# One program per engine for both phases, and another order of the last two heads

### Which function is being tuned?

```python
# x: (8, 512, 256); 16 heads, 192 query features (128 + 64 with rope), latent of 64
xn = layernorm(x)
q  = rmsnorm(xn @ q_a_w.T, q_a_ln) @ q_b_w.T
ckv, k_rope = split(xn @ kv_a_w.T)
k_nope, v = split(rmsnorm(ckv, kv_a_ln) @ kv_b_w.T)
s  = softmax(causal(q_full @ k_full.T * SCALING)) @ v  @ o_w.T
h  = gelu(einsum("becd,edf->becf", xn by expert, w1) + b1)      # 8 experts, 64 tokens each per row of the batch
z  = einsum("becf,efd->becd", h, w2) + b2
out = x + s * silu(z)
```

### What was edited?

The two phases hand back one function per engine, and one block calls both of them in turn; the waits that the end of the first block gave are written out. The causal mask is made by GpSimd in the front, VectorE waits for the stores of the tokens before its first probabilities, and TensorE and the loads wait for the front's own jobs by semaphore. The bias input lies in the tile `z`. In the front the statistics, root and normalisation of a quarter's second unit are made one step after those of the first, not four; the load of the first tokens moves ahead of the store of expert 4's result. At the end the last block of the last head's probabilities is turned in the same step as the other two, the last two heads are mixed in steps 514 and 515 (before: 517 and 521), each in a score bank of its own, the last pair is turned in step 517 (before: 524), and the addition of the last half's residual is VectorE's.

Most lines of the diff only change their indentation; without these, and cut to its core:

```diff
-BLOCK_STEPS = ((4, 5, 6), (4, 4, 5))
+BLOCK_STEPS = ((4, 5, 6), (4, 4, 4))
+LAST_MIX, LAST_TURN = (2, 3), 5
...
+            first = front(nc, own, ctx, bank, keep, ...)
...
+            then = attend(nc, own, ctx, bank, keep, xt_dram, z_dram, x, out)
+        with nc.Block() as block:
+            @block.tensor
+            def _(pe):
+                first["tensor"](pe)
+                then["tensor"](pe)
...
# front
-    b1_in = sb("b1_in", [EXPERTS * FT, P])
+    b1_in = z[0:EXPERTS * FT, 0, 0:P]
-    def norm_steps(back):
-        return {step_of["norm", (q, 0)] - back: q for q in range(HALVES, NORMS)}
-    STATS_AT, ROOT_AT, NORM_AT = norm_steps(4), norm_steps(3), norm_steps(2)
+    def norm_steps(first):
+        return {2 * FT * (q // HALVES - 1) + first + q % HALVES: q for q in range(HALVES, NORMS)}
+    STATS_AT, ROOT_AT, NORM_AT = norm_steps(3), norm_steps(4), norm_steps(5)
+    keep["tokens_stored"] = [(stored, 16 * 2 * KD * TILES // 2) for stored in s_xt]
+    keep["first_latents"] = s_work, number["latent", TILES - 1] + 1
+    keep["first_queries"] = [left(number["head_queries", j]) for j in range(GH)]
...
                 if e in (3, 4):
                     load_pair(e + 3)
+                if e == 4:
+                    load_first_tokens()
...
-                if e == 4:
-                    load_first_tokens()
...
# front, GpSimd, before its first step
+        pool.memset(mask[:], 0.0).then_inc(s_mask, 1)
+        pool.wait_ge(s_mask, 1)
+        pool.affine_select(out=mask[:, SEQ - P:], in_=mask[:, SEQ - P:], compare_op=ALU.is_ge, fill=NEG, base=0,
+                           pattern=[[-1, P]], channel_multiplier=1).then_inc(s_mask, 1)
...
# attend
         timed += [(UNITS * b + 2 * TILES * j + MIXED_TURN, ("mixedT", b, j)) for j in range(PAIRS)
+                  if (b, j) != (BATCH - 1, PAIRS - 1)]
+    timed.append((UNITS * BATCH + LAST_TURN, ("mixedT", BATCH - 1, PAIRS - 1)))
+    def mixing_at(s):
+        h = head_at(s, MIX)
+        if h is not None and h < BY_DMA:
+            return h
+        return BY_DMA + LAST_MIX.index(s - UNITS * BATCH) if s - UNITS * BATCH in LAST_MIX else None
+    def mix_home(h):
+        return mix_bank if h < BY_DMA else score_bank[h - BY_DMA]
...
# attend, SyncE
-                sp.wait_ge(s_result, 2 * BATCH - 1 + half)
+            sp.wait_ge(*((s_last, 1) if half else (s_result, 2 * BATCH - 1)))
...
# attend, GpSimd
-                if s % UNITS in OUT_STEPS and b > 0:
+            if s % UNITS in OUT_STEPS and b > 0 and s < STEPS - 1:
...
# attend, VectorE
-            dve.wait_ge(s_mask, 2)
+        dve.wait_ge(keep["s_mask_made"], 2)
+        for stored in keep["tokens_stored"]:
+            dve.wait_ge(*stored)
-                h = head_at(s, MIX + 1)
+            h = mixing_at(s - 1)
...
+                if (b, half) == (BATCH, 1):
+                    dve.wait_ge(s_out, 2 * b + half + 1)
+                    dve.wait_ge(s_residual, 32 * b)
+                    dve.tensor_tensor(gate[:, rows, :], gate[:, rows, :], aside[:, rows, :], ALU.add) \
+                        .then_inc(s_last, 1)
...
# attend, TensorE
-                    if t == 0 and ("queryT", b, (g, j)) in number:
-                        pe.wait_ge(*left(number["queryT", b, (g, j)]))
+                if t == 0:
+                    pe.wait_ge(*(left(number["queryT", b, (g, j)]) if b + g > 0 else keep["first_queries"][j]))
-                h = head_at(s, MIX)
+            h = mixing_at(s)
...
+                if h < BY_DMA:
                     pe.wait_ge(s_mix_free, h + 1)
+                else:
+                    pe.wait_ge(s_scores_free, 2 + UNITS * BATCH)
```

More of the change, by code:

```diff
@@ L166, in build, with _ @@
         with ExitStack() as own:
-            front(nc, own, bank, keep, x, q_a_w, q_a_ln, q_b_w, kv_a_w, kv_a_ln, kv_b_w, o_w, b1, w1, w2, b2, cos_t, sin_t,
-                  xt_dram, z_dram)
+            first = front(nc, own, ctx, bank, keep, x, q_a_w, q_a_ln, q_b_w, kv_a_w, kv_a_ln, kv_b_w, o_w, b1, w1, w2, b2, cos_t,
+                          sin_t, xt_dram, z_dram)
         with ExitStack() as own:
-            attend(nc, own, bank, keep, xt_dram, z_dram, x, out)
+            then = attend(nc, own, ctx, bank, keep, xt_dram, z_dram, x, out)
+        with nc.Block() as block:
+            @block.sync
+            def _(sp):
+                first["sync"](sp)
+                then["sync"](sp)
+            @block.gpsimd
+            def _(pool):
+                first["gpsimd"](pool)
+                then["gpsimd"](pool)
+            @block.scalar
+            def _(act):
+                first["scalar"](act)
+                then["scalar"](act)
+            @block.vector
+            def _(dve):
+                first["vector"](dve)
+                then["vector"](dve)
+            @block.tensor
+            def _(pe):
+                first["tensor"](pe)
+                then["tensor"](pe)
 def root(pool, keep, copied, done, t):
@@ new lines, in scalar, with split_w1, split_w2, take @@
+    def scalar(act):
+        small = (
+            (b1_in[:, :], b1.rearrange("e (k p) -> (e k) p", p=P), s_bias),
+            (q_ln[:, 0:1], q_a_ln[0:P].unsqueeze(1), s_gains),
+            (q_ln[0:64, 1:2], q_a_ln[P:Q_LORA].unsqueeze(1), s_gains),
+            (q_ln[64:P, 1:2], q_a_ln[P:Q_LORA].unsqueeze(1), s_gains),
+            (kv_ln[:, :], kv_a_ln.unsqueeze(0).to_broadcast([P, KV_LORA]), s_gains),
+            (wa_in[:, 0, :], q_a_w[0:P, :], s_small),
+            (wa_in[0:Q_LORA - P, 1, :], q_a_w[P:Q_LORA, :], s_small),
+            (wa_in[Q_LORA - P:P, 1, :], kv_a_w[0:KV_LORA, :], s_small),
+            (wa_in[0:ROPE, 2, :], kv_a_w[KV_LORA:KV_LORA + ROPE, :], s_small),
+        )
+        for dst, src, loaded in small:
+            act.dma_start(dst, src).then_inc(loaded, 16)
+        def split_w1(e, k):
+            act.wait_ge(s_w1[e % 2], 16 * (e // 2 + 1))
+            cols = slice(k * P, (k + 1) * P)
+            act.copy(w1_h[:, :, cols], w1_in[:, e % 2, :, cols]).then_inc(s_w1h, 1)
+        def split_w2(e, k):
+            act.wait_ge(s_w2, 16 * (e + 1))
+            if e > 0:
+                act.wait_ge(s_down, FT * (e - 1) + k + 1)
+            act.copy(w2_h[:, k, :], w2_in[:, k, :]).then_inc(s_w2h, 1)
+        def take(n):
+            kind, at = jobs[n]
+            ps = bank[home_of[n]]
+            act.wait_ge(s_work, n + 1)
+            if kind == "norm":
+                q, k = at
+                if q % HALVES == 0 and k == 0 and q // HALVES >= 2:
+                    act.wait_ge(s_xt[q // HALVES % 2], 16 * 2 * KD)
+                ins = act.copy(xt_h[quarter(q)][:, k, unit_cols(q)], ps[:, :])
+            elif kind == "turn":
+                ins = act.copy(wot[:, :, :], ps[:, :].rearrange("p (h n) -> p h n", h=2))
+            elif kind == "query":
+                act.wait_ge(s_gains, 16 * GAINS)
+                for i in range(2):
+                    ins = act.activation(keep["wq_h"][:, i, at * PW:(at + 1) * PW], ps[:, i * PW:(i + 1) * PW],
+                                         ACT.Copy, scale=q_ln[:, i:i + 1])
+            elif kind == "output":
+                ins = act.activation(keep["wo_h"][:, at, :], ps[:, 0:DIM], ACT.Copy, scale=OUT_SCALE)
+            elif kind == "down":
+                ins = act.copy(keep["wa_h"][:, at, :], ps[:, 0:LATENT])
+            elif kind == "latent":
+                ins = copy_latents(act, keep, ps, at)
+            elif kind == "flip":
+                ins = copy_flips(act, keep, ps, 0, at)
+            elif kind == "tile_queries":
+                g, t = at
+                act.wait_ge(s_xt[0], 16 * 2 * KD * 2)
+                ins = act.copy(keep["q_tok"][:, g, t, :, :], ps[:, :].rearrange("p (h f) -> p h f", h=GH))
+            elif kind == "head_queries":
+                act.wait_ge(s_w1s, FT * EXPERTS)
+                ins = copy_query_turns(act, keep, ps, 0, at)
+            else:
+                ins = act.copy(keep["b1t"][:, :], ps[:, 0:EXPERTS * FT])
+            ins.then_inc(s_work_hi, 1)
+        act.wait_ge(s_const, 3)
+        act.activation(keep["warm"][:, :], keep["minus_half"][:, 0:1], ACT.Gelu)
+        for n in range(KD):
+            take(n)
+        for k in range(2):
+            split_w1(0, k)
+        for n in range(KD, FIRST):
+            take(n)
+        for k in range(2, FT):
+            split_w1(0, k)
+        for s in range(STEPS):
+            e, k = divmod(s, FT)
+            act.wait_ge(s_up, s + 1)
+            if s >= 2:
+                act.wait_ge(s_act, s - 1)
+            act.wait_ge(s_work_hi, number["bias", 0] + 1)
+            act.activation(gelu[:, s % 2, :], up[s % 3][:, :], ACT.Gelu, bias=keep["b1t"][:, s:s + 1]) \
+                .then_inc(s_gelu, 1)
+            if w1_split(s):
+                split_w1(*w1_split(s))
+            for n in at_step[s]:
+                take(n)
+            of, tiles = w2_splits(s)
+            for j in tiles:
+                split_w2(of, j)
```

(248 more changed lines are left out.)

1040 lines of the change are left out of this document (358 added, 682 removed).

### Where does the old version spend its time?

One profiled execution on the slowest core, in us unless ns is written; L12 is line 12 of the kernel. 1 busy time (PEld: TensorE's weight loads), 2 busy tenths in 40 slices (PEclk: granted clock), 3 DMA queues, 4 the chain that ended last, 5 costly groups with the idle time before them and its releaser, 6 DMA issues.

```text
span 993.9 us, 26297 instructions
## 1 busy us (share of the span) xinstructions
PE 951.0 (96%) x9099; PEld 852.7 (86%) x9099; DVE 856.3 (86%) x2300; ACT 777.1 (78%) x2209; POOL 558.0 (56%) x762
## 2 busy tenths in 40 slices
PE   4999998999999999999999999999999999999986
PEld 3888887988798899898989888998989898889875
DVE  6968787676689989989899999899989999999995
ACT  3544544543899999988999898999989998998883
POOL 4323342731586579549845974796489459754400
PEclk9999999999899999999999999999999999999999
DMA  9685584500667867776887678667867886877783
GB/s 313 198 263 174 163 262 143 151 26 1 136 115 137 168 127 140 153 163 107 152 153 154 117 149 165 136 131 144 178 111 143 150 162 108 159 124 143 140 156 83
DMA packets 400532, 146.56 MB, mean 147 GB/s; under 512 B 342672, under 2 KB 394768, under 8 KB 400400
## 3 DMA queue, kind: packets, MB, share of 16 engines
q1 hardware_dynamic: 399488, 144.49, 67.8%
q10 hardware_dynamic: 912, 0.39, 0.1%
HBM read 45.48 MB, written 16.78 MB: 63 GB/s over the span
## 4 chain that ended last, share of the span: by engine, by line
PE 66%; DVE 4%; ACT 2%; issue 2%; POOLq 0%; POOL 0%; DVEq 0%
PE bank L231 23%; PE bank L257 13%; PE bank L1305 11%; PE bank L1288 8%; PE bank L263 5%; PE bank L1269 3%; DVE probs L1171 2%; PE bank L1254 2%; DVE split L1203 2%; ACT probs L1123 1%; ACT split L1132 1%; PE bank L245 0%; ACT q_tok L1103 0%; PE bank L246 0%; PE bank L247 0%
## 5 line engine op out<-in xcount | busy, mean ns | idle before, releaser
L1123 ACT ACTIVATE probs<-probs,neg_max 128x128 f32<-128x128 f32 (+3 forms) x512 | 292.4, 571 | 21.4 <-DVE neg_max L1171 19.1
L1171 DVE CUSTOM_DVE_ANT_0 probs<-bank,mask 128x128 f32<-128x128 f32 (+3 forms) x512 | 248.7, 486 | 63.1 <-PE bank L231 51.4
L1203 DVE SCALAR_TENSOR_TENSOR split<-probs,split 128x768 f16<-128x768 f32 x252 | 249.0, 988 | 0.1
L220 POOL TENSOR_TENSOR q_turn<-q_tok,cos 128x256 f32<-128x256 f32 x120 | 110.6, 922 | 168.9 <-ACT q_tok L1103 165.4
L1132 ACT ACTIVATE split<-probs 128x768 f16<-128x768 f32 x252 | 187.5, 744 | 0.0
L231 PE MATMUL bank<-keyt_h,qt_h 128*128 128x256 f32 (+2 forms) x384 | 147.0, 383 | 11.6 <-DVE neg_max L1171 8.6
L1305 PE MATMUL bank<-lat,turned 128*128 128x64 f16 x3840 | 134.2, 193 | 0.4 <-issue 0.3
L226 POOL TENSOR_TENSOR q_tok<-q_turn 128x256 f32<-128x256 f32 x120 | 126.7, 1056 | 9.4
L231 PE MATMUL bank<-keyt_h,qt_l 128*128 128x256 f32 (+2 forms) x384 | 130.0, 339 | 0.0
L231 PE MATMUL bank<-keyt_l,qt_h 128*128 128x256 f32 (+2 forms) x384 | 129.8, 338 | 0.0
L673 ACT ACTIVATE gelu<-bank,b1t 128x512 f32<-128x512 f32 x64 | 44.3, 692 | 108.1 <-PE bank L873 105.0
(11 more groups left out here) (145 smaller groups left out, 2479.8 us busy)
## 6 DMA issues: line engine op xcount, KB each, us to landing
w_in<-in_L_ffn_w SPq DMA_DIRECT2D x16, 1024.0 KB, 7.6
xs<-xt_scratch SPq DMA_DIRECT2D x28, 256.0 KB, 3.3
x_in<-in_L_attn_hidden_states SPq DMA_DIRECT2D x8, 512.0 KB, 4.8
z_scratch<-z SPq DMA_DIRECT2D x16, 256.0 KB, 3.4
gate<-z_scratch SPq DMA_DIRECT2D x16, 256.0 KB, 3.2
aside<-in_L_attn_hidden_states SPq DMA_DIRECT2D x16, 256.0 KB, 3.2
out<-gate SPq DMA_DIRECT2D x16, 256.0 KB, 2.8
turned<-split SPq DMA_TRANSPOSE x252, 3.5
```

The source lines that it names most:

```text
L220: engine.tensor_tensor(q_turn[:, 0], tok, keep["cos"][:, t, :].unsqueeze(1).to_broadcast([P, GH, ROPE]), ALU.mult)
L1123: act.activation(span, span, ACT.Exp, scale=-1.0, bias=neg_max[:, t:t + 1], accum_out=sums[:, h % 2, t:t + 1]).then_inc(s_probs, 1)
L1171: dve.tensor_tensor_reduce(out=probs[:, h % 2, home(t)], in0=score_bank[s % 2][:, 0:N], in1=mask[:, SEQ - N:SEQ], scale=-SCALE, scalar=-NE ...
L1203: dve.scalar_tensor_tensor(split[:, h % 2, 1, cols], probs[:, h % 2, cols], P_SCALE, split[:, h % 2, 0, cols], ALU.mult, ALU.subtract).the ...
```

### How fast was the old version?

| | before |
|---|---|
| median of three runs | 993.95 us (993.91 to 994.51) |
| profiled execution | 995.71 us, span 993.9 us |
| TensorE busy | 951.0 us (96%) |
| VectorE, ScalarE, GpSimd busy | 856.3, 777.1, 558.0 us |
| mean granted TensorE clock, 248.5 to 273 us | lower than elsewhere: 0.50 in each us from 250 to 255 |
| mix of one head (30 matmuls), pieces on the chain near the end | 0.88 to 1.03 us |
| turning of one pair (4 transposes), near the end | 0.63 to 0.64 us |
| copy of a turned pair on ScalarE, near the end | 0.59 us |
| projection of one pair (12 matmuls), near the end | 1.40 to 1.49 us |

### What did the forecast say?

TensorE, busy for 951 of 993.9 us, was taken to bound the kernel; 5.5 us from the front, 4.0 from the seam and 4.0 from the end sum to 13.5 us, giving 980.5 us, range 976.5 to 985.5.

### What happened to the run time?

New time over old: 0.9875, so faster.

The changed kernel took 982.21 us, the median of four runs (981.66 to 982.77), against 994.23 us for the kernel before beside it (993.91 to 995.08): ratio 0.9875, 95% interval 0.9862 to 0.9887, 12.0 us less.

What follows compares the result with a forecast made beforehand.

Steps and rivals of the forecast that it cites:

- The front: Front: three earlier normalisations and the earlier token load were to give back 5.5 of 6.2 us.
- The load's term: Front, before 170 us: issuing the first tokens' load earlier removes a 1.89 us wait and 1.7 us of half-clock work.
- The normalisations' term: Front: normalising second units three steps earlier removes a 1.06 us loss and smaller waits of 1.25 and 0.30 us.
- the closer statistics: Front, VectorE: if they delay the first half's normalisation, TensorE stops about 4 us in each of three quarters, with half clock.
- The seam: Between front and attention: one program was to give 4.0 us, 2.0 from an earlier start and some 2 from the clock.
- The first step: Seam: TensorE waits only for score banks freed behind VectorE's last bias addition; starts 2.0 us earlier, gap about 1.45 us.
- The second step: Seam: the shrunken gap leaves the clock alone, so half clock from 249 to 255 us goes, worth some 2 us.
- the order of the last two heads: End: last block transposed before a mix, mixes and turnings back to back; last projection near 983.45 us, 3.0 us gained.
- the last addition: End: GpSimd's two additions take 2.48 us in series; moving the second to VectorE gives another 1.0 us.

### Why was the prediction right, and which of its steps were not?

The forecast was 980.5 us with a range of 976.5 to 985.5; the kernel took 982.21 us, 12.0 us less than before (ratio 0.9875). **The cause of the gain: TensorE, which bounds the kernel, no longer waits for the first tokens' load, no longer stops between the two programs, and no longer waits between the last heads.** With one of the three put back at a time the changed kernel took 4.6, 5.0 and 4.0 us more (than 982.7 us, an estimate for their chip from the changed kernel's ratio; the kernel before took 995.16 us there). Together that is 13.6 us, against some 12.4 us gained on that chip, which agrees within what such differences are good to (2 us each).

**The front: forecast 5.5 us, measured 5.1 us in the traces: 4.0 us for the load and 2.1 us for the normalisations, less 1.0 us at the start.** The forecast gave 2.6 us to waits for late normalisations and 3.6 us to the load of the tokens (its wait and the half clock behind it), less some reserve. The 1.0 us at the start is this execution's and not the change's: its first matmuls ran slowly, while in four runs of the changed kernel with one later part undone they did not.

- The load's term held. It was queued behind a weight load of 1 MB; issued at 143.7 us and not at 163.0, it is there when TensorE comes for it, and TensorE fills the stretch from 160 to 175 us. Between the GELUs of steps 44 and 46 the kernel before took 10.95 us and the changed one 6.98. With the load put back alone the kernel took 987.28 us, 4.6 us more, with a wait of 3.3 us and half clock behind it.
- The normalisations' term came true in part. Bringing statistics and normalisation of the second unit next to those of the first did remove the waits near 52, 107 and 163 us. But it made a new one: the second unit's normalisation (1.80 us on VectorE) now stands directly ahead of a split of the activations, and TensorE stood near 41 us for 1.7 to 2.1 us until it had that split. What was left was 2.1 us against the kernel before, and 1.8 to 2.3 us against the changed kernel with the normalisations apart again. In four other executions half clock followed the new wait, and only 0.3 to 0.4 us were left. By the medians the kernel took 985.06 us with the normalisations apart, against 984.47 us for the changed kernel itself on the same chip (the kernel before: 996.98 us): a difference within the intervals. The forecast had warned of the closer statistics, but of another wait, for the first unit's normalisation, of about 4 us in each of three quarters; the traces show one wait, in one quarter.

**The seam: forecast 4.0 us, measured 5.2 us in the traces, and 5.0 us when the two blocks were put back; both steps of the forecast were wrong, in opposite directions, so that the sum came close by luck.**

- The first step said that TensorE must wait for VectorE's last two bias additions, because the increments that free the score banks stand behind them in VectorE's program: a gap of 1.45 us. The gap was 0.22 us. TensorE started 0.18 us after the first addition had started and 1.1 us before the second ended. An increment that stands alone is done by VectorE's sequencer, which runs ahead of the additions it has handed on. The Trainium skill has this in "Perfetto Trace Analysis", section "Per-engine timelines": a VectorE instruction goes into a wait queue and the sequencer is then ready for the next one, whereas the sequencer executes a sequencer-only instruction itself; this trace agrees (0.18 us).
- The second step said that a gap of 1.45 us leaves the clock alone, since one of 1.83 us near the end had done so. With a wait put in that makes the gap 1.53 us, the granted clock fell to 0.50, the lower of its two levels, matmuls of 512 columns took 0.63 us and not 0.40 us for three microseconds, and the kernel took 985.59 us, about 2.9 us more. One gap that cost no clock elsewhere was no rule. Had the first step been right, the seam would have given 2.1 to 2.6 us and not 4, and the kernel would have taken some 984.7 us (an estimate from that run's ratio of 0.9904), just inside the range; the mistake in the second step was hidden by the mistake in the first.
- With the two phases in two blocks again, and everything else changed, the gap was 3.58 us, half clock followed, and the kernel took 987.70 us. So the border of the blocks, not the late mask, made the stop. That run gave back 4.3 of the 5.2 us in the traces; the origin of the other 0.8 us stays open.

**The end: forecast 3.0 us for the order of the last two heads and 1.0 us for the last addition, measured 3.3 and 0.5 us.** The order was reckoned piece by piece from durations in the trace (mix 0.9, turning 0.63, copy 0.6, projection 1.4 us), and that held: with the old order alone put back, the end took 3.3 us longer and the kernel 986.71 us. The addition was mis-sized: GpSimd's two took 2.48 us one after the other, and the one that VectorE took over still took 1.32 us, from 975.65 us. In the front of the kernel before, an operation of the same size (`act_l<-gelu,act_h`) takes VectorE 0.69 us whenever GpSimd is idle, and 1.10 to 1.17 us in 33 of the 46 cases in which GpSimd works beside it; here GpSimd's addition ran at the same time, from 975.16 to 976.42 us. That this overlap is the cause was not tested by a run. The Trainium skill, "SBUF — State Buffer", section "Who interferes with whom", says that a VectorE instruction with two inputs in SBUF contends with a GpSimd instruction that reads SBUF, and that the shared ports are an exclusive lock; the trace agrees in that VectorE's addition, begun 0.49 us after GpSimd's, ended only 0.55 us after it.

**The middle: forecast nothing, measured nothing.** The lead stays between 10.26 and 10.50 us from the 17th exponential to the last.

### What carries over to other kernels?

Look for stops of the busiest engine at the borders of a program, where a barrier, table loads and first waits come together, and count the half clock that may follow a stop as part of its price. A load that is queued behind a large transfer can be worth moving for more than its wait, since the half clock behind the wait goes too. A job pulled earlier on an engine that is nearly full in that stretch can make a new wait: look at what it then stands ahead of, not just at the place that waited.

### What did the runs show of the hardware that I had not expected?

- A semaphore increment that stands alone in VectorE's program let TensorE start 0.18 us after the start of the first of two additions that stand ahead of it, 1.1 us before the second ended; whoever wants it to mean "the additions are done" must hang it on the addition or wait. Here nothing was lost by it: the additions read banks 3 and 4, and the first scores go to banks 0 and 1.
- A stop of 1.53 us lowered the granted clock of TensorE at the seam (granted clock 0.50 for three microseconds, matmuls of 0.63 us), while one of 1.83 us near the end of the kernel before did not (30 mixing matmuls in 1.04 us just as earlier). The wait of 1.7 to 2.1 us near 41 us was followed by half clock in four of the six profiles that have it; the two others are those in which the first matmuls had run slowly until after 18 us. What decides stays open here.
- At the start, the changed kernel's first matmuls of 512 columns took 0.63 us from 15.8 to 18.4 us, those of the kernel before 0.40 us, with nearly the same work ahead of them; the stretch shows a granted clock of 1.00 for both. So in the first 20 us the matmuls' durations tell the clock better than the column does.
